# Gated graph layers on one core: packed fp16 parts turned in 32x32 blocks and through DRAM, a skewed order of layers, and feature-major copies of input and result

**Profiler page.** How to read it: one execution, slowest core, us unless ns; L and a number is a source line. 1 busy time by engine, 2 the same in 40 slices (tenths; PEclk the granted TensorE clock), 3 DMA queues, 4 the chain that set the end, 5 groups by cost and what they waited for, 6 DMA issues and landing times.

```text
span 248.4 us, 4703 instructions
## 1 busy us (share of the span) xinstructions
PE 232.6 (94%) x1370; PEld 121.2 (49%) x1370; DVE 178.7 (72%) x380; ACT 183.0 (74%) x316; POOL 160.7 (65%) x185
## 2 busy tenths in 40 slices
PE   7759889999999999999999999999999999999971
PEld 4334345454455554545555545454555554545530
DVE  0985758698877578798866777889677565665754
ACT  3274897888888587988888669899887686867640
POOL 4344787759875758588976586688867656464320
PEclk9986999999999999999999999999999999999997
DMA  7990013464665425545536342335236242423113
GB/s 195 291 282 4 4 37 67 98 141 118 138 127 127 114 59 130 120 125 128 131 107 148 84 95 53 63 63 105 43 75 135 65 106 46 81 45 63 24 55 114
DMA packets 74156, 24.87 MB, mean 100 GB/s; under 512 B 48746, under 2 KB 74096, under 8 KB 74144
## 3 DMA queue, kind: packets, MB, share of 16 engines
q1 hardware_dynamic: 73616, 24.33, 42.8%
q0 software_dynamic: 128, 0.20, 0.3%
q10 hardware_dynamic: 400, 0.20, 0.3%
HBM read 8.98 MB, written 4.19 MB: 53 GB/s over the span
## 4 chain that ended last, share of the span: by engine, by line
PE 86%; DVE 7%; ACT 3%; POOL 1%; issue 1%; DVEq 0%; ACTq 0%; POOLq 0%
PE ps_r L297 8%; PE ps_z L298 8%; PE ps_r L301 8%; PE ps_z L297 8%; PE ps_z L301 8%; PE ps_r L298 8%; PE ps_u L349 4%; PE ps_n L387 4%; PE ps_u L350 4%; PE ps_n L389 4%; PE ps_n L388 4%; PE ps_n L297 4%; PE ps_n L301 4%; PE ps_n L298 4%; PE ps_turn L397 3%; PE ps_turn L306 1%
## 5 line engine op out<-in xcount | busy, mean ns | idle before, releaser
L732 POOL TENSOR_TENSOR kept<-z_sb,state 128x512 f32<-128x512 f32 x48 | 61.0, 1271 | 50.6 <-ACT z_sb L473 44.9
L636 DVE SCALAR_TENSOR_TENSOR ps_n<-z_sb,ps_n 128x512 f32<-128x512 f32 x48 | 33.4, 695 | 48.3 <-ACT ps_n L486 48.1
L486 ACT ACTIVATE ps_n<-ps_n,biases,back_scale 128x512 f32<-128x512 f32 x48 | 36.0, 750 | 38.8 <-PE ps_n L389 38.8
L479 ACT ACTIVATE r_sb<-ps_r,gate_bias,back_scale 128x512 f32<-128x512 f32 x48 | 37.1, 772 | 4.7 <-PE ps_r L301 4.7
L473 ACT ACTIVATE z_sb<-ps_z,gate_bias,back_scale 128x512 f32<-128x512 f32 x48 | 37.1, 773 | 0.0
L737 POOL TENSOR_TENSOR state<-state 128x512 f16<-128x512 f32 x32 | 37.0, 1156 | 0.0
L629 DVE SCALAR_TENSOR_TENSOR ps_n<-ps_n,bhn_scaled,r_sb 128x512 f32<-128x512 f32 x48 | 35.9, 749 | 0.0
L622 DVE SCALAR_TENSOR_TENSOR u<-ps_u,u 128x512 f16<-128x512 f32 x48 | 32.8, 684 | 2.9 <-ACT u L491 1.4
L644 DVE SCALAR_TENSOR_TENSOR state<-ps_n,kept 128x512 f32<-128x512 f32 x48 | 33.2, 691 | 1.6
L457 ACT ACTIVATE normed<-x_all,shift,inv_std 128x128 f32 (+1 forms) x64 | 27.3, 493 | 4.4 <-POOL shift L719 4.4
L349 PE MATMUL ps_u<-adj_one,nodes 128*128 (+1 forms) x192 | 27.1, 222 | 2.6 <-POOL nodes L723 2.0
(11 more groups left out here) (103 smaller groups left out, 484.1 us busy)
## 6 DMA issues: line engine op xcount, KB each, us to landing
x_all<-in_x SPq DMA_DIRECT2D x16, 256.0 KB, 3.9
adj_int<-in_adj SPq DMA_DIRECT2D x16, 256.0 KB, 4.2
out_h<-x_all SPq DMA_DIRECT2D x16, 256.0 KB, 2.3
nodes<-state SPq DMA_TRANSPOSE x64, 2.4
state<-nodes SPq DMA_TRANSPOSE x24, 2.5
wih_rows<-in_L_gnn_w_ih ACTq DMA_DIRECT2D x1, 192.0 KB, 3.8
wl_rows<-in_L_gnn_weight SPq DMA_DIRECT2D x1, 192.0 KB, 3.4
whh_rows<-in_L_gnn_w_hh POOLq DMA_DIRECT2D x1, 192.0 KB, 5.3
```

The costliest lines, as they stand in the source:

```text
L479: act.activation(r_sb[:, :], ps_r[it.parity][:, :], ACT.Sigmoid, bias=gate_bias[:, R:R + 1], scale=back_scale[:, R:R + 1]).then_inc(s_r, 1)
L486: act.activation(bank[:, :], bank[:, :], ACT.Tanh, bias=biases[:, NN:NN + 1], scale=back_scale[:, NN:NN + 1]).then_inc(s_tanh, 1)
L636: dve.scalar_tensor_tensor(out=ps_n[it.parity][:, :], in0=z_sb[:, it.parity, :], scalar=1.0, in1=ps_n[it.parity][:, :], op0=ALU.subtract, ...
L732: pool.tensor_tensor(kept[:, it.parity, :], z_sb[:, it.parity, :], state[:, source(it), it.j, :], ALU.mult).then_inc(s_kept, 1)
```

**Timings so far.**

| What | Value |
|---|---|
| Median of three runs | 249.69 us (249.66 to 251.05) |
| Profiled execution: own time, span | 250.35 us, 248.4 us |
| TensorE busy | 232.6 us (94%) |
| VectorE busy | 178.7 us (72%) |
| ScalarE busy | 183.0 us (74%) |
| GpSimd busy | 160.7 us (65%) |
| Chain that ended last | TensorE 86%, VectorE 7%, ScalarE 3% |
| Mean granted TensorE clock | 0.979 |
| DMA packets | 74156, of which 48746 under 512 B |

**Task.**

```python
h = jnp.maximum(_layernorm(x, axis=-1), 0.0)
A = (adj != 0).astype(x.dtype)
for i in range(3):
    m = jnp.einsum('bnd,de->bne', h, weight[i])
    aggr = jnp.einsum('bst,bsd->btd', A, m)
    gi, gh = aggr @ w_ih.T + b_ih, h @ w_hh.T + b_hh
    r, z = sigmoid(i_r + h_r), sigmoid(i_z + h_z)
    n = tanh(i_n + r * h_n)
    h = (1.0 - z) * n + z * h
return x + h
```

**Change tried.** The high and low fp16 parts of a state value become the two halves of one 32-bit word. VectorE turns such words in 32x32 blocks, four DMAs write the blocks to a DRAM buffer in their turned place, and one DMA reads the whole back; this replaces the transposing DMAs in 37 cases. Six item results and the first five groups are turned by TensorE. The node words lie with the graph innermost, so the aggregation loads its weights at a stride of 8 fp16 elements (16 bytes), and the hidden products stream the packed parts at a stride of 2. The order of items is skewed over layers and written out without a loop. x is given twice, by nodes and by features, and the result leaves by features: GpSimd scales x and adds it to the kept part, VectorE's last operation makes the result, and the turn of the result on TensorE is gone. The weights come in other layouts, so that the first products need no transposes. Preparation (statistics, normalisation, adjacency) follows tables of steps.

```diff
-STATS_AT = {3: 0, 5: 1, 7: 2, 9: 3}
...
+ORDER = ([(1, 0), (1, 1), (1, 2), (1, 3), (2, 0), (2, 1), (1, 4), (2, 2), (3, 0), (1, 5), (2, 3), (3, 1)]
+         + [i for g in range(6, GROUPS) for i in ((1, g), (2, g - 2), (3, g - 4))]
+         + [(2, GROUPS - 2), (2, GROUPS - 1)] + [(3, g) for g in range(GROUPS - 4, GROUPS)])
...
+TURNED = ((1, 0), (1, 1), (2, 0), (1, GROUPS - 1), (2, GROUPS - 2), (2, GROUPS - 1))
+URGENT = ((1, 2), (2, GROUPS - 3))
+TURNED_FIRST = range(5)
...
+        def part(layer, g, c):
+            return words[:, layer, g % SLOTS, :].bitcast(F16).rearrange("p (n c) -> p c n", c=2)[:, c, :]
...
+        def node_part_by_graph(layer, g, c):
+            return nodes[:, layer, g % SLOTS, :].bitcast(F16).rearrange("p (d g c) -> p c g d", g=GPG, c=2)[:, c]
...
         def _(sp):
-            def flip(dst, src, done):
-                sp.dma_start_transpose(dst.rearrange("p (b n) -> p b n", n=P), src).then_inc(done, 16)
...
+            def write_flipped(what):
+                k = BOUNCE_NO[what]
+                sp.wait_ge(s_flip, k + 1)
+                for i in range(GPG):
+                    sp.dma_start(bounce[k].rearrange("(j s) (i x) -> i s j x", j=GPG, i=GPG)[i],
+                                 flipped[i * Q:(i + 1) * Q, k % SLOTS, :].rearrange("s (j x) -> s j x", j=GPG)
+                                 ).then_inc(s_landed[k % SLOTS], 16)
+            def read_back(what):
...
+                sp.dma_start(dst, bounce[k]).then_inc(landed(what)[0], 16)
...
         def _(pe):
             def setup():
...
-                for g in range(GATES):
-                    m = pe.transpose(ps_r[0][:, g * P:(g + 1) * P], wih_rows[:, g, :], ident[:, :])
...
+                pe.wait_ge(s_win, 16)
+                for g in range(GATES):
+                    pe.matmul(products[g][:, 0:LAYERS * P], w_in_sb[:, g * P:(g + 1) * P], w_in_sb[:, GATES * P:],
+                              start=True, stop=True).then_inc(s_prod[g], 1)
...
-                    a = adj_one[:, bass.ds(it.group * N + b * P, P)]
-                    pe.matmul(ps_u[:, cols], nodes16[:, source(it), it.j, 0, cols], a, start=True, stop=False)
+                    a = adj_one[:, g % ONE_SLOTS, cols]
+                    pe.matmul(ps_u[:, cols], node_part_by_graph(layer - 1, g, 0)[:, b, :], a, start=True, stop=False)
...
-                if b2 is not None and b2.layer == LAYERS:
-                    turn(b2)
+                if b3 is not None and b3 in TURNED:
+                    turn(b3)
...
         def _(dve):
-            def result(it):
-                dve.wait_ge(s_turn, it.group + 1)
-                cols = group_columns(it.group)
-                dve.scalar_tensor_tensor(out=x_all[:, cols], in0=ps_turn[:, :], scalar=1.0 / H_SCALE,
-                                         in1=x_all[:, cols], op0=ALU.mult, op1=ALU.add).then_inc(s_taken, 1)
...
+                    dve.scalar_tensor_tensor(out=result[:, g % SLOTS, :], in0=kept[:, n % 2, :], scalar=1.0 / H_SCALE,
+                                             in1=ps_n[n % 2][:, :], op0=ALU.mult, op1=ALU.subtract).then_inc(s_state, 1)
...
+            def flip(what):
+                layer, g = what
+                k = BOUNCE_NO[what]
+                if layer == 0:
+                    dve.wait_ge(s_nodes0, g + 1)
+                    src = nodes[:, 0, g % SLOTS, :].rearrange("p (i d g) -> p i g d", i=GPG, g=GPG)
+                    dst = flipped[:, k % SLOTS, :].rearrange("p (i g s) -> p i g s", i=GPG, g=GPG)
+                else:
+                    dve.wait_ge(s_lo, splits(what))
+                    src = words[:, layer, g % SLOTS, :].rearrange("p (g j s) -> p j g s", g=GPG, j=GPG)
+                    dst = flipped[:, k % SLOTS, :].rearrange("p (j d g) -> p j g d", j=GPG, g=GPG)
+                wait_before(dve, s_landed[k % SLOTS], k // SLOTS * GPG * 16)
+                dve.transpose(dst, src).then_inc(s_flip, 1)
...
         def _(pool):
+            def scaled_x(g):
+                pool.wait_ge(s_xt[g % SLOTS], (g // SLOTS + 1) * 16)
+                wait_before(pool, s_kept, done(LAYERS, g - 2))
+                pool.tensor_scalar(x_scaled[:, g % 2, :], x_turned[:, g % SLOTS, :], H_SCALE, None, ALU.mult).then_inc(s_xs, 1)
...
+                    pool.wait_ge(s_zh, lasts(it))
+                    pool.wait_ge(s_xs, g + 1)
+                    pool.tensor_tensor(kept[:, n % 2, :], kept[:, n % 2, :], x_scaled[:, g % 2, :], ALU.add).then_inc(s_kept, 1)
```

More of the change, by code:

```diff
@@ L35 @@
 P = 128
+Q = 32
 GPG = 4
@@ L78 @@
[L78 to L96, removed]
+GROUPS = 16
@@ new lines @@
+SLOTS = 4
+X_SLOTS = 8
+ONE_SLOTS = 8
+NORM_SLOTS = 2
+LAG = 3
+ORDER = ([(1, 0), (1, 1), (1, 2), (1, 3), (2, 0), (2, 1), (1, 4), (2, 2), (3, 0), (1, 5), (2, 3), (3, 1)]
+         + [i for g in range(6, GROUPS) for i in ((1, g), (2, g - 2), (3, g - 4))]
+         + [(2, GROUPS - 2), (2, GROUPS - 1)] + [(3, g) for g in range(GROUPS - 4, GROUPS)])
+ITEMS = len(ORDER)
+AT = {item: n for n, item in enumerate(ORDER)}
+TURNED = ((1, 0), (1, 1), (2, 0), (1, GROUPS - 1), (2, GROUPS - 2), (2, GROUPS - 1))
@@ new lines, with steps_of @@
+URGENT = ((1, 2), (2, GROUPS - 3))
+TURNED_FIRST = range(5)
+def steps_of(early, ahead):
+    return {g: early.get(g, AT[1, g] - ahead) for g in range(GROUPS)}
+STATS = steps_of({0: -1, 1: -1, 2: 0, 3: 1, 4: 1, 5: 2, 6: 4}, 9)
+MOMENTS = steps_of({0: -1, 1: -1, 2: 0, 3: 1, 4: 2, 5: 3, 6: 4}, 8)
+SHIFT = steps_of({0: -1, 1: -1, 2: 0, 3: 1, 4: 2, 5: 3, 6: 5}, 8)
+NORM_A = steps_of({0: -1, 1: 0, 2: 1, 3: 2, 4: 3, 5: 4, 6: 6}, 7)
+NORM_B = steps_of({0: -1, 1: 0, 2: 1, 3: 2, 4: 4, 5: 5}, 6)
+HI0 = steps_of({0: -1, 1: 0, 2: 1, 3: 2, 4: 4, 5: 5}, 5)
@@ new lines @@
+LO0 = steps_of({0: -1, 1: 0, 2: 1, 3: 2, 4: 4, 5: 6}, 5)
+TURN0 = {0: -1, 1: 0, 2: 1, 3: 2, 4: 5}
+FLIP0 = {g: AT[1, g] - 4 for g in range(GROUPS) if g not in TURNED_FIRST} | {5: 6}
+STATE0 = steps_of({0: -1, 1: 0, 2: 1, 3: 2, 4: 5, 5: 8}, 1)
+X_SCALED = {g: AT[3, g] - 1 for g in range(GROUPS)}
+LOAD_X = {g: g - SLOTS if g < X_SLOTS else NORM_B[g - X_SLOTS] + 1 for g in range(SLOTS, GROUPS)}
+LOAD_ADJ = {g: max(MOMENTS[g - SLOTS] + 1, 0) for g in range(SLOTS, GROUPS)}
+LOAD_X_TURNED = {g: 3 + g if g < SLOTS else X_SCALED[g - SLOTS] + 1 for g in range(GROUPS)}
@@ new lines @@
+LATE = URGENT + ((0, 5),)
+FLIP = {(0, g): m for g, m in FLIP0.items()} | {
+    i: AT[i] + (2 if i in URGENT else 3) for i in ORDER if i[0] < LAYERS and i not in TURNED}
+BOUNCES = sorted(FLIP, key=lambda what: (FLIP[what], what in LATE, -what[0]))
+BOUNCE_NO = {what: k for k, what in enumerate(BOUNCES)}
+BACK = {what: m if what in URGENT else m + 1 for what, m in FLIP.items()}
+TURN_USERS = sorted([(m, 1, (0, g)) for g, m in TURN0.items()] + [(AT[i] + 3, 0, i) for i in TURNED])
+TURN_USERS = [what for _, _, what in TURN_USERS]
@@ L98, in build, with at_step @@
+def at_step(table, m):
+    return [k for k, step in table.items() if step == m]
+def build(nc, x_n, x_f, adj, w_in, w_hid, out):
     with ExitStack() as ctx:
@@ L113, in build @@
         ps_u, ps_turn = psum("ps_u"), psum("ps_turn")
-        x_all = sb("x_all", [P, graphs * P], F32)
-        adj_int = sb("adj_int", [P, graphs * P], I32)
-        adj_one = sb("adj_one", [P, graphs * P], F16)
+        products = [ps_n[0], ps_n[1], ps_r[1]]
+        turned_rows = [ps_z[1], ps_n[1], ps_r[1]]
+        x_all = sb("x_all", [P, X_SLOTS, N], F32)
+        x_turned = sb("x_turned", [P, SLOTS, N], F32)
+        x_scaled = sb("x_scaled", [P, 2, N], F32)
+        result = sb("result", [P, SLOTS, N], F32)
+        adj_int = sb("adj_int", [P, SLOTS, N], I32)
+        adj_one = sb("adj_one", [P, ONE_SLOTS, N], F16)
         ident = sb("ident", [P, P], F32)
         idle_ones = sb("idle_ones", [P, N], F16)
[L122 to L126, removed]
+        w_in_sb = sb("w_in_sb", [P, (GATES + LAYERS) * P], F32)
+        w_hid_sb = sb("w_hid_sb", [P, GATES * P + 2 * GATES], F32)
         w_rows = sb("w_rows", [P, GATES, SLOTS_W, P], F32)
@@ L196, in build @@
+        s_turn, s_nhi, s_nlo = sem("s_turn"), sem("s_nhi"), sem("s_nlo")
         block = ctx.enter_context(nc.Block())
         def wait_before(eng, s, value):
[L200 to L213, removed]
@@ L215, in group_columns, with done, count, splits @@
-        def group_columns(group):
-            return bass.ds(group * N, N)
-        x_src, adj_src = x.rearrange("g n d -> n g d"), adj.rearrange("g s t -> s g t")
+            if value > 0:
+                eng.wait_ge(s, value)
+        def done(layer, g):
+            return AT[layer, g] + 1 if g >= 0 else 0
+        def count(among, what):
+            return sum(1 for i in ORDER[:AT[what] + 1] if among(i))
+        def splits(what):
+            return count(lambda i: i[0] < LAYERS, what)
@@ new lines, in turns, with lasts, by_graph, part0 @@
+        def turns(what):
+            return count(lambda i: i in TURNED, what)
+        def lasts(what):
+            return count(lambda i: i[0] == LAYERS, what)
```

(285 more changed lines are left out.)

519 lines of the change are left out of this document (242 added, 277 removed).

**Outcome.** Change in run time: +14.6%.

The changed kernel took 286.67 us (median; 285.04 to 288.06) against 249.97 us of the kernel before in the same comparison: a ratio of 1.1457 (95% interval 1.138 to 1.1535). It is 36.7 us slower; 240 us had been predicted. The profiled execution has a span of 286.2 us, 37.8 us more than before. Some executions of a kernel took over 1.5% longer than its fastest one, and the ratios leave these out.

What follows compares the result with a forecast made beforehand. TensorE was taken to set the time. About 3.5 us from turns, 5 us at the start and 2 us at the end made 10.5 us less, against 1 us of new TensorE waits: 240 us, between 230 and 253.

Steps and rivals of the forecast that it cites:

- the price of a turned state: In TensorE's stream, six turns of states come in, each priced like a result turn, which holds TensorE for 0.44 us.
- all new waits of TensorE: Allowance of 1 us for TensorE waiting on the fuller other engines, GpSimd and VectorE.
- The slower case: Aggregation weights read at 16-byte stride: loads taking twice 54 ns add 21 us, about 261 us; slower overall had chance 0.21.
- stays below TensorE's time: GpSimd gains 16 additions of 1.27 us and 16 scalings, yet stays below TensorE's time, though near it in the middle.
- The flips: VectorE gains 37 flips, put at 0.7 us by the operation of the same size.
- The removed result turns: In TensorE's stream 15 of 16 result turns leave the middle and seven turns come in: about 3.5 us less.
- The end: The last turn, 0.64 us, and the copy after it go, with their waits about 2 us less.
- the 5 us at the start: With weights laid out as the first products want them, the fourth item was expected about 5 us earlier.

**Why the prediction was wrong.**

The forecast was 240 us, faster by 10 us; the kernel took 286.67 us against 249.97 us, slower by 36.7 us.

**Main cause.** Six states are turned by TensorE and then copied from PSUM into the node tile by ScalarE (high part) and VectorE (low part), one after the other, and the next layer of the same group waits for both. The change lays out the node tile with the graph innermost, so the two copies write one fp16 value every 16 bytes (and VectorE's reads the high part back at that step). They took 2.46 and 2.44 us. With only these six written densely they took 0.59 and 0.69 us and the kernel took 263.01 us: 23.7 us less, nearly two thirds of the 36.7 us. Per turned state the two copies lose 3.6 us, which is 21.7 us for six. TensorE waited 18.5 us for them, and matmuls behind the gaps took 0.43 us instead of 0.22 us, at the lower of TensorE's two clock levels.

The SBUF holds 16-byte lines, and every access that goes on to a new line is penalised, according to the Trainium skill, page "SBUF — State Buffer", section "Door 1: The DMA port swizzle". The writes of this case agree in direction: 2.46 us at a step of 16 bytes, 0.59 us dense. TensorE's weight loads at the same step cost far less, as told below.

**The step that failed: the price of a turned state.** The prediction charged each of the six states that TensorE turns with the 0.44 us of the turn on TensorE. That number was right (0.45 us), but a turn is a chain: turn, ScalarE copy, VectorE copy, aggregation. The prediction put the two copies at nothing, without a reason, and allowed 1 us for all new waits of TensorE. Measured were 4.9 us of copies in a row for each turned state and 18.5 us of waits for them. With dense copies the chain of 0.45 + 0.59 + 0.69 us hides almost whole behind the nine input matmuls that follow the turn (0.6 us of waits are left); with strided ones it doesn't.

**The slower case named the right property in the wrong place.** The prediction's case for a slower kernel was the 16-byte step, but on TensorE's weight loads, with 21 us if each load cost another 54 ns. The loads did rise from 99 to 148 ns each, yet the matmuls of an aggregation followed each other at 62 instead of 56 ns (the prediction's 54 ns was slightly low). Together with the step of 2 in the hidden products (227 instead of 216 ns) an item grew from 4.33 to 4.47 us. With TensorE reading densely, and nothing else changed, three items in the middle still took 14.31 us against 14.37 us. With the six states written densely and x not added, the same edit was worth 5.3 to 5.8 us (258.05 to 252.75 us, or 252.3 us without the two longest of ten executions). The loads by themselves cost 48 x 8 x 6 ns, 2.3 us, not 21 us; that the same step of 16 bytes slowed the kernel on another engine was not in that case's reasoning.

**GpSimd did not stay clear of TensorE's time.** The prediction held that GpSimd, fuller by additions and scalings of x, stays below TensorE's time. It priced the 16 additions at 1.27 us (measured 1.28 us) and gave the 16 scalings no price; they took 1.50 us each. In the middle three items took 14.37 us, and 13.41 us, without gaps on TensorE, once GpSimd neither scaled nor added x. That edit gave 6.7 us alone and 5.0 us on top of the dense copies. Copies, addition and TensorE's reads together account for some 34 of the 36.7 us.

**The flips were mis-sized.** A flip, VectorE's turn of words in 32x32 blocks, took 1.12 us instead of the 0.7 us that were put. In the middle VectorE still had room (79.36 of 95 us busy), and without the addition of x TensorE had no gap there, so this did not set the middle.

**What held.** The removed result turns were worth their 0.44 us each: before, the 31 item intervals of the middle took 139.08 us, 4.8 us over 31 x 4.33 us. With the six states written densely, x not added and TensorE reading densely, all of them but one take 4.33 us. The end became shorter by 2.2 us once the gaps were closed (14.20 to 12.00 us from the last aggregation), near the 2 us that were predicted. Of the 5 us at the start the first item had 4.4 us, the fourth only 1.6 us: TensorE waits 5.7 us before items 1 to 3 for GpSimd's low parts of the normalised nodes. For item 1 such a part stood in GpSimd's program behind the scale of the next group, which waited 2.62 us for VectorE. Another order was not tried.

**What stays open.** With these three edits together the kernel takes 252.75 us, by the ratio still 0.7% over before and far from 240 us. In its profiled execution it gains 4.7 us up to the first item, 3.5 us in the middle and 2.3 us at the end, and loses 3.7 us from the first to the fourth item, 9.0 us from the fourth to the twelfth and 1.2 us near the end. Of the 9.0 us, 5.8 us are TensorE's waits: 3.0 us for one read-back from DRAM, 2.1 us for new states and 0.7 us for a turned node part. The read-back was issued 8.4 us after the flip of its state had ended, behind writes, loads and a read-back of other data on the one queue that issues them. Whether the order on that queue, the skewed order of items, the slower flips or the preparation is the cause was not tried.

**What to carry to other kernels.**

Price a transpose by the whole chain until its consumer can start, copies included, and check the step in bytes of every write that the new layout brings, not only of the reads on the engine that is the bottleneck. A layout that suits one path (the DRAM bounce) can be wrong for the few items on another path, and these few may stand exactly where nothing else fills TensorE. A gain on the busiest engine is only paid out once no other engine's cycle is longer: dense reads on TensorE took three items of the middle from 14.37 to 14.31 us while GpSimd's cycle stood, and from 13.41 to 12.99 us once it was gone.

**What the hardware showed.**

- Writing 512 fp16 values per partition from PSUM took ScalarE 0.59 us dense, and 2.46 us with a value every 16 bytes; VectorE, which also reads 512 values at the same step, 0.69 and 2.44 us. With a step of 4 bytes a copy of the same size from the turned PSUM tile took ScalarE 0.74 us and VectorE 0.73 us.
- With weights at a step of 16 bytes TensorE's short matmuls (128 columns) followed each other nearly at the dense pace, 62 against 56 ns, although one load lasted 148 against 99 ns.
- Turning 128x512 32-bit words in 32x32 blocks took VectorE 1.10 to 1.12 us on average.
- A scaling of 512 fp32 values on GpSimd (1.50 us, one input) took longer than an addition of two such inputs (1.28 us).
